# Memory output of a perceiver layer: sums within half blocks on TensorE, mean square as a column per token

**Profile.** How to read it: one execution, slowest core, us unless ns; L and a number is a source line. 1 busy time by engine, 2 the same in 40 slices (tenths; PEclk the granted TensorE clock), 3 DMA queues, 4 the chain that set the end, 5 groups by cost and what they waited for, 6 DMA issues and landing times. The chain is left out here.

```text
span 1418.3 us, 36550 instructions
## 1 busy us (share of the span) xinstructions
PE 1259.0 (89%) x14690; PEld 868.7 (61%) x14690; DVE 950.7 (67%) x2129; ACT 666.0 (47%) x1336; POOL 174.8 (12%) x226
## 2 busy tenths in 40 slices
PE   4799999999999999999579689981489999999997
PEld 2477777777777777777445467760346566666564
DVE  8566666666666666665569577767756666666665
ACT  5466666666666566666266322111134434343443
POOL 2322222222222222210000000100000000000000
PEclk9899999999999999999789799985689999999999
DMA  5534433433444443322200000000143444434342
GB/s 171 150 95 118 118 99 87 111 105 99 116 111 102 119 109 95 96 61 46 66 1 1 1 1 1 1 1 0 28 136 111 122 116 117 118 115 126 107 129 71
DMA packets 56629, 119.65 MB, mean 84 GB/s; under 512 B 13808, under 2 KB 27376, under 8 KB 56496
## 3 DMA queue, kind: packets, MB, share of 16 engines
q1 hardware_dynamic: 56496, 117.74, 30.3%
HBM read 74.94 MB, written 1.84 MB: 54 GB/s over the span
## 5 line engine op out<-in xcount | busy, mean ns | idle before, releaser
L477 DVE TENSOR_REDUCE mx<-bank 128x1 f32<-128x384 f32 (+1 forms) x512 | 283.4, 569 | 133.3 <-PE bank L605 132.5
L605 PE MATMUL bank<-kT,qblk 96*128 96x384 f16 (+1 forms) x512 | 172.3, 339 | 15.9 <-issue 11.2
L628 PE MATMUL bank<-qblk,kT 98*128 98x128 f16 (+1 forms) x1664 | 177.6, 219 | 9.2 <-ACT weights_room L378 6.8
L289 POOL TENSOR_TENSOR ctx<-rows_room,ctx 128x384 f16<-128x384 f32 (+1 forms) x128 | 121.1, 950 | 426.7 <-DVE ctx L466 417.2
L628 PEld LDWEIGHTS bank<-qblk,kT 98*128 98x128 f16 (+1 forms) x1664 | 125.1, 99 | 59.7 <-ACT qblk L383 9.6
L1906 ACT ACTIVATE hidh<-hid 128x512 f16<-128x512 f32 x96 | 60.4, 629 | 197.9 <-DVE hid L1949 197.9
L378 ACT ACTIVATE rows_room<-bank 128x384 f32<-128x384 f32 (+1 forms) x256 | 131.4, 515 | 38.7 <-PE bank L628 38.4
L378 ACT ACTIVATE weights_room<-bank 128x384 f32<-128x384 f32 (+1 forms) x256 | 129.7, 514 | 36.6 <-PE bank L628 35.7
L591 PE MATMUL bank<-wkvh,ctx 128*128 128x256 f16 (+1 forms) x832 | 145.1, 275 | 0.0
L471 DVE SCALAR_TENSOR_TENSOR kl<-bank,bk_scaled,kh 128x384 f16<-128x384 f32 (+1 forms) x128 | 80.7, 632 | 75.4 <-ACT kh L360 74.9
L585 PE MATMUL bank<-ctx,wkvh 128*128 128x384 f16 (+1 forms) x512 | 109.9, 337 | 10.5 <-POOL ctx L289 10.2
(11 more groups left out here) (290 smaller groups left out, 2132.9 us busy)
## 6 DMA issues: line engine op xcount, KB each, us to landing
rows_room<-in_ctxT_dram SPq DMA_DIRECT2D x32, 800.5 KB, 5.1
kT<-kh SPq DMA_DIRECT2D x256, 100.1 KB, 2.6
cw<-cw_rows SPq DMA_DIRECT2D x192, 128.0 KB, 2.6
kT<-kl SPq DMA_DIRECT2D x128, 100.1 KB, 2.6
wgu<-in_guT_dram SPq DMA_DIRECT2D x48, 256.0 KB, 2.7
wd<-in_downT_dram SPq DMA_DIRECT2D x48, 128.0 KB, 2.6
q_rows<-v SPq DMA_DIRECT2D x24, 64.0 KB, 2.0
ctx<-in_x_dram SPq DMA_DIRECT2D x1, 1024.0 KB, 6.0
```

The costliest lines, as they stand in the source:

```text
L289: pool.tensor_tensor(ctx_hl[u][1][:, j, c0:c0 + w], raw[:, j, c0:c0 + w], ctx_hl[u][0][:, j, c0:c0 + w], ALU.subtract).then_inc(ctx_low, 1)
L477: dve.tensor_reduce(mx[:, h, p, n:n + 1], score[n % 2][:, 0:COLS[n][1]], AX.X, ALU.max).then_inc(mx_done, 1)
L605: pe.matmul(score[n % 2][:, 0:w], qblk[u][0:STACK, g, :, :].rearrange("p h q -> p (h q)"), kT[u][0:STACK, g, c0:c0 + w], start=True, stop= ...
L628: ins = pe.matmul(keyed[n % 2][0:rows, s * P:(s + 1) * P], kT[u][:, g, m0:m0 + rows], qblk[u][:, g, :, :].rearrange("p h q -> p (h q)"), s ...
```

**Old kernel.**

| What | before |
|---|---|
| median of three runs | 1418.53 us |
| the profiled execution's own time | 1420.01 us |
| its span | 1418.3 us |
| TensorE busy | 1259.0 us (89%) |
| VectorE busy | 950.7 us (67%) |
| ScalarE busy | 666.0 us (47%) |
| mean granted TensorE clock | 0.951 |
| 960.0 to 1010.3 us: TensorE, VectorE, ScalarE busy | 12.71, 38.08, 6.45 us |
| granted clock in that stretch | 0.57 |

**Reference program.**

```python
def step(carry, inp):
    ...
    upd_n = (surprise > 0.7).astype(x.dtype)
    nS = nS + upd_n * (nu_t - nS) * 0.1
    out_f = jnp.einsum('bq,bqv->bv', q_t, fH)
    out_s = jnp.einsum('bq,bqv->bv', q_t, sH)
    out_t = pw_t[:, 0:1] * out_f + pw_t[:, 1:2] * out_s + pw_t[:, 2:3] * nS
    return (fH, sH, nS), out_t
_, outs = jax.lax.scan(step, init, xs)
of = jnp.swapaxes(outs, 0, 1)
of = of * jax.lax.rsqrt(jnp.mean(of * of, axis=-1, keepdims=True) + 1e-6)
x = x + (of * norm_w) @ Wo              # norm_w (128,), Wo (128, 256)
x = x + ffn(layernorm(x))               # router over 64 experts, top 8
```

**Modification.**

- Instead of subtracting each contribution from `m.out` on VectorE, the kernel makes all eight of them into buffers of their own, and TensorE adds `m.out` and the eight contributions in PSUM by products with the identity, in two halves of eight sequences, written in the order sequence, group, step. The copy of `m.out` no longer changes the sign, and the sum is subtracted from the gate's result.
- The squares are made by ScalarE, for half of the tokens at a time. Their sum is a product with the squares as weights and one column of ones: one value per token on the tokens' partitions, in place of a row on all partitions.
- `norm_w` is multiplied into `Wo`. The projection takes the outputs before their normalisation, and the factor, 1 over the root by Sqrt and reciprocal, is applied with the residual sum.
- Roots, residual sums, statistics and layer norm run by halves of the tiles; transposed tiles are copied by ScalarE except for two.

```diff
@@ -1447,7 +1447,7 @@
 
             def copy_outs(n):
                 act.wait_ge(o_ready, n + 1)
-                act.activation(m.out[:, 0, n * P:(n + 1) * P], outb[n % 2][:, 0:P], ACT.Copy, scale=-1.0).then_inc(o_read, 1)
+                act.activation(m.out[:, 0, n * P:(n + 1) * P], outb[n % 2][:, 0:P], ACT.Copy).then_inc(o_read, 1)
 
             copy_base(0, 0)
             for n in range(NB):
@@ -1571,102 +1571,146 @@
                                       sig4[:, n, t, :].unsqueeze(1).unsqueeze(1).broadcast_to([P, 2, 2, BATCH]), ALU.mult
                                       ).then_inc(w_ready, 1)
                     dve.wait_ge(w_ready, T + 1)
-            dve.wait_ge(o_read, NB)
-            out3 = m.out[:, 0, :].rearrange("p (g r) -> p g r", g=GROUPS)
-            w_half = w[:, :, 0, :, :, :].rearrange("p x n (h t) b -> p x (n h) (t b)", t=HALF)
+
+
+def memory_output(nc, io, c, t, m, f, s, w, bank):
+
+
+
+    half_sum, half_sq, half_tiles = bank[4:6], bank[6:8], TILES // 2
+    COLS_H = TOK // 2
+    with ExitStack() as ctx:
+        def sem(name):
+            return ctx.enter_context(nc.semaphore(name))
+
+        tmp = ctx.enter_context(nc.sbuf_tensor("mo_tmp", [P, TOK], F32))
+        keep = ctx.enter_context(nc.sbuf_tensor("mo_keep", [P, TOK], F32))
+        eps = ctx.enter_context(nc.sbuf_tensor("mo_eps", [P, 1], F32))
+        rms = ctx.enter_context(nc.sbuf_tensor("mo_rms", [P, TILES], F32))
+        dve_done, later_ready, added, combined = sem("o_dve_done"), sem("o_later_ready"), sem("o_added"), sem("o_combined")
+        squared, summed, rooted, consts = sem("o_squared"), sem("o_summed"), sem("o_rooted"), sem("o_consts")
+        projected, var_ready, y_ready, turned = sem("o_projected"), sem("o_var_ready"), sem("o_y_ready"), sem("o_turned")
+        block = ctx.enter_context(nc.Block())
+
+        DVE_TILES = (5, 7)
+
+        def group(h):
+            return slice(half_tiles * h, half_tiles * (h + 1))
+
+        def half(a, h):
+            return a[:, COLS_H * h:COLS_H * (h + 1)]
+
+        def batches(a, h):
+            return a.rearrange("p g (t b) -> p g t b", b=BATCH)[:, :, :, BATCH // 2 * h:BATCH // 2 * (h + 1)]
+
+        def turned_tile(n):
+            return (t.yT[:, :, n * P:(n + 1) * P], bank[n][:, 0:DM].rearrange("p (j q) -> p j q", j=CI))
+
+        @block.vector
+        def _(dve):
+            done = Tally(dve_done)
+
+            def then(ins):
+                dve.wait_ge(dve_done, done.inc(ins))
+
+            dve.memset(eps[:, :], 1e-6).then_inc(consts, 1)
+            dve.tensor_scalar(w.o[:, :], w.o[:, :], w.norm[:, 0:1], None, ALU.mult).then_inc(consts, 1)
+            w_half = s.w_rows[:, :, 0, :, :, :].rearrange("p x n (h t) b -> p x (n h) (t b)", t=HALF)
             for d in range(HALF):
-                later_out = s.later_out[d % 2]
                 span = (HALF - d) * BATCH
                 i0 = PAIR_O.index((0, d)) * BATCH
                 for x in range(2):
-                    done.inc(dve.tensor_tensor(later_out[:, x, :, 0:span], f.co[:, x, :, i0:i0 + span], w_half[:, x, :, 0:span],
-                                               ALU.mult))
-                own = out3[:, :, d * BATCH:HALF * BATCH]
-                for x in range(2):
-                    dve.wait_ge(dve_done, done.n)
-                    done.inc(dve.tensor_tensor(own, own, later_out[:, x, :, 0:span], ALU.subtract))
-            dve.wait_ge(dve_done, done.n)
-
-
-def memory_output(nc, io, c, t, m, w, bank):
-
-
-    with ExitStack() as ctx:
-        def sem(name):
-            return ctx.enter_context(nc.semaphore(name))
-
-        tmp = ctx.enter_context(nc.sbuf_tensor("mo_tmp", [P, TOK], F32))
-        keep = ctx.enter_context(nc.sbuf_tensor("mo_keep", [P, TOK], F32))
-        dve_done, sq_ready, summed, rooted = (sem("o_dve_done"), sem("o_sq_ready"), sem("o_summed"),
-                                                    sem("o_rooted"))
-        normed, projected, var_ready, std_ready = sem("o_normed"), sem("o_projected"), sem("o_var_ready"), sem("o_std_ready")
-        y_ready, turned, moved = sem("o_y_ready"), sem("o_turned"), sem("o_moved")
-        block = ctx.enter_context(nc.Block())
-
-        @block.vector
-        def _(dve):
-            done = Tally(dve_done)
-
-            def then(ins):
-                dve.wait_ge(dve_done, done.inc(ins))
-
-
-            by_batch = [a.rearrange("p (t b) -> p b t", b=BATCH) for a in (m.sig[:, :], m.out[:, 0, :])]
-            then(dve.tensor_scalar(tmp[:, :].rearrange("p (b t) -> p b t", b=BATCH), by_batch[0], 0.7, 0.1, ALU.is_gt, ALU.mult))
+                    dve.tensor_tensor(s.later[d][:, x, :, :], f.co[:, x, :, i0:i0 + span], w_half[:, x, :, 0:span], ALU.mult
+                                      ).then_inc(later_ready, 1)
+            by_batch = m.sig[:, :].rearrange("p (t b) -> p b t", b=BATCH)
+            then(dve.tensor_scalar(tmp[:, :].rearrange("p (b t) -> p b t", b=BATCH), by_batch, 0.7, 0.1, ALU.is_gt, ALU.mult))
             then(dve.tensor_scalar(keep[:, :], tmp[:, :], -1.0, 1.0, ALU.mult, ALU.add))
             then(dve.memset(keep[:, :].rearrange("p (b t) -> p b t", t=STEPS)[:, :, 0], 0.0))
             then(dve.tensor_tensor(m.nu[:, :], m.nu[:, :], tmp[:, :], ALU.mult))
             then(dve.tensor_tensor_scan(tmp[:, :], keep[:, :], m.nu[:, :], 0.0, ALU.mult, ALU.add))
             then(dve.tensor_tensor(tmp[:, :], tmp[:, :], m.pw2[:, :], ALU.mult))
-            then(dve.tensor_tensor(tmp[:, :].rearrange("p (b t) -> p b t", b=BATCH),
-                                   tmp[:, :].rearrange("p (b t) -> p b t", b=BATCH), by_batch[1], ALU.add))
-            dve.tensor_tensor(m.sig[:, :], tmp[:, :], tmp[:, :], ALU.mult).then_inc(sq_ready, 1)
-
             for h in range(2):
-                dve.wait_ge(summed, h + 1)
-                done.inc(dve.tensor_scalar(keep[:, 512 * h:512 * h + 512], bank[h][:, :], 1.0 / DS, 1e-6, ALU.mult, ALU.add))
-            dve.wait_ge(dve_done, done.n)
-            dve.sem_inc(sq_ready, 1)
-
-            dve.wait_ge(rooted, 2)
-            dve.scalar_tensor_tensor(out=tmp[:, :], in0=tmp[:, :], scalar=w.norm[:, 0:1], in1=keep[:, :],
-                                     op0=ALU.mult, op1=ALU.mult).then_inc(normed, 1)
-            for n in range(TILES):
-                dve.wait_ge(projected, n + 1)
-                last = done.inc(dve.tensor_tensor(t.x[:, n, :], bank[n][:, 0:DM], t.x[:, n, :], ALU.add))
-            dve.wait_ge(dve_done, last)
-            last = row_stats(dve, t, t.x, done)
-            dve.wait_ge(dve_done, last)
-            dve.sem_inc(var_ready, 1)
-            dve.wait_ge(std_ready, 1)
-            last = normalise(dve, t, t.y, t.x, done)
-            dve.wait_ge(dve_done, last)
-            dve.sem_inc(y_ready, 1)
-            for n in range(TILES):
+                dve.wait_ge(added, h + 1)
+                dve.tensor_tensor(half(tmp, h), half(tmp, h), half_sum[h][:, :], ALU.subtract).then_inc(combined, 1)
+            for h in range(2):
+                own = range(half_tiles * h, half_tiles * (h + 1))
+                dve.wait_ge(rooted, h + 1)
+                then(dve.reciprocal(rms[:, group(h)], rms[:, group(h)]))
+                for n in own:
+                    dve.wait_ge(projected, n + 1)
+                    last = done.inc(dve.scalar_tensor_tensor(out=t.x[:, n, :], in0=bank[n][:, 0:DM], scalar=rms[:, n:n + 1],
+                                                             in1=t.x[:, n, :], op0=ALU.mult, op1=ALU.add))
+                dve.wait_ge(dve_done, last)
+                for n in own:
+                    last = done.inc(dve.bn_stats(t.stat[:, n, :], t.x[:, n, :]))
+                dve.wait_ge(dve_done, last)
+                for n in own:
+                    last = done.inc(dve.bn_aggr(t.mv[:, n, :], t.stat[:, n, :]))
+                dve.wait_ge(dve_done, last)
+                dve.tensor_scalar(t.var[:, group(h)], t.mv[:, group(h), 1], EPS_LN, None, ALU.add).then_inc(var_ready, 1)
+            dve.wait_ge(later_ready, 2 * HALF)
+            for h in range(2):
+                dve.wait_ge(rooted, 2 + h + 1)
+                then(dve.reciprocal(t.rstd[:, group(h)], t.std[:, group(h)]))
+                for n in range(half_tiles * h, half_tiles * (h + 1)):
+                    dve.tensor_scalar(t.y[:, n, :], t.x[:, n, :], t.mv[:, n, 0:1], t.rstd[:, n:n + 1],
+                                      ALU.subtract, ALU.mult).then_inc(y_ready, 1)
+            for n in DVE_TILES:
                 dve.wait_ge(turned, n + 1)
-                dve.tensor_copy(t.yT[:, :, n * P:(n + 1) * P],
-                                bank[n][:, 0:DM].rearrange("p (j q) -> p j q", j=CI)).then_inc(moved, 1)
+                dst, src = turned_tile(n)
+                dve.tensor_copy(dst, src)
 
         @block.scalar
         def _(act):
-            act.wait_ge(sq_ready, 2)
-            act.activation(keep[:, :], keep[:, :], ACT.Ln).then_inc(rooted, 1)
```

(90 more changed lines are left out.)

**Effect.** The kernel now needs 1.1% less time.

The changed kernel took 1402.92 us (median of four runs, 1401.59 to 1405.50) against 1418.47 us before: a ratio of 0.9893, 95% interval 0.9876 to 0.9911. The profiled execution is the fastest of the four: 1401.59 us, span 1399.9 us against 1418.3 us. The experiments ran on two chips. On the one of the first four the kernel before took 1422.12 us (median of 21 runs) and the changed kernel 1401.62 us, a ratio of 0.9867 (0.9846 to 0.9887); on the one of the last two the kernel before took 1420.11 us (median of 7).

A forecast was written before the change was run, and what follows sets the result against it. VectorE was taken to set the pace: gate's end 974.5, then 0.7, 3.5, 3.4, 6.8, 1.5 and a microsecond for handovers, about 991.5 instead of 1010.3. That is 18.5 us less: 1400 us, range 1397 to 1406.

The forecast's parts named there:

- the sums hide behind VectorE: After the scan: TensorE's sums of 6144 columns end near 973, before VectorE ends multiplications and gate at about 974.5.
- Ln, Exp and their table load go too: In the memory output's normalisation: Ln, Exp and their table load are removed; no separate size given.
- later stages shift unchanged: Stages behind the memory output: they start about 18.5 us sooner and keep their own times.

**Why the prediction was right, and where it missed.**

**The main cause: the chain through VectorE between scan and routing became 19.7 us shorter.** The memory output took 49.98 us before and 30.31 after (30.20 in a second trace), while the span fell from 1418.3 to 1399.9 us. The prediction had this stage end 31.2 us behind the scan's last copy (991.5 less 960.3), and forecast 1400 us with a range of 1397 to 1406. The median was 1402.92 us, so range and direction held. That the stage's end was forecast at 991.5 and stands at 991.61 is partly luck: VectorE took 13.2 us from the scan's last copy to the gate's end, where 14.2 were forecast, and the scan's last copy came 1.0 us later in this trace.

**Where the 19.7 us come from.** With only the sums moved to TensorE the stage fell by 7.3 us (the kernel took 1416.65 us, on a chip where the kernel before took 1422.12), since eight subtractions and a strided sum left VectorE. With the new tail alone (mean square as a column per token, factor applied with the residual sum, halves) it fell by 10.4 us (1413.06 us on the same chip). Of the remaining 2 us 1.8 are shown to be the clock: the kernel with the tail alone did its first projections and sums of squares at TensorE's lower level, in 2.04 and 1.70 us, the changed kernel in 1.10 and 0.95. When products that nothing reads kept TensorE busy in the tail-only kernel, the same rows fell to 1.10 and 0.95 us and the stage from 39.56 to 37.74 us. Working by halves is the small part of the tail: taking all eight tiles at a time cost 1.15 to 1.26 us of the stage.

**The step "the sums hide behind VectorE" held, but without the reserve that was forecast.** The prediction had the rise of the clock after 3.4 us of sums and their end 1.5 us ahead of the gate's. In the trace the granted clock was 0.50 for about 5 us (0.50 from 961.6 to 966.3, and up again at about 966.7), the sums took 13.1 us where 11.9 were forecast, and they ended at 974.73 with VectorE's subtraction already running on the first half. VectorE had no wait; in the kernel with the sums alone, where it starts without scaling the weights first, it waited 0.34 us. The Trainium skill, "TensorE: Matmul & The Clock Gate", section "What's actually happening", says that the point at which the clock rises varies from run to run. No such variation shows for these sums: in two traces of the changed kernel and one each of the kernels without halves in the tail, with the sums alone and with one state's sums left out, the granted clock of stretches of half a microsecond puts the rise 4.9 to 5.1 us behind the first sum each time.

**The step that was not in the prediction: the sums also serve the products behind them.** It priced two projections, the sums of squares and the root together at about 3.5 us, without saying at which clock. They took 4.0 us behind the first half's sum (974.61 and half of 1.28, so 975.25, to 979.22, the reciprocal included), with the clock high. With the sums of one state left out, TensorE stood idle for 5.09 us ahead of the projections, the clock fell back, and the stage grew to 32.27 us: less work, 2 us more. That kernel took 1406.82 us against 1401.62 us of the changed kernel on the same chip; in its trace routing took 25.20 us, 3.3 more than in that of the changed kernel there, and that this comes from the missing sums is not shown.

**The step "Ln, Exp and their table load go too" was wrong about table loads.** Before, the stage had three loads of 1.28 us: those at 973.75 and 991.81 ran while the function that they served still waited, and one, for Exp at 989.44, lay on the chain. After, one is left, and it lies on the chain too: the load for the root that replaces Ln and Exp stands between the first sum of squares and the first root (977.41 to 978.69). The Trainium skill, "ScalarE: Activation LUTs", section "What ACT_TABLE_LOAD costs", gives about 1283 ns for the load and about 1380 ns for a drain with it. The load agrees with the 1.28 us here; the trace has the root's own instruction start at 978.71, 0.02 us behind the load, so no such drain shows. Nor does it in the kernel before, where Ln ended at 989.43 and Exp started at 990.74, 1.31 us later, with a load in between.

**The step "later stages shift unchanged" failed.** Routing took 21.89 us before and 23.04 in the changed kernel's trace. The router's 32 small products ran at a granted clock of 1.00 in 3.76 us before; after, the clock fell while they ran and they took 4.91 us. The whole range was seen: 3.75 us in a second trace of the changed kernel, 7.06 us with routing at 25.2 us in one trace each of the five kernels with parts of the change. So routing took up to 3.3 us more or less with the same instructions; at least 1.15 us of that came without any edit. The two traces of the changed kernel differ by 3.6 us, of which 1.15 are routing's, 2.8 lie ahead of the scan's end and only 0.1 in the changed stage. The medians lie 15.55 us apart, 4.1 us less than the 19.67 us of the stage. The traced pair shows 1.3 us of this (up to the scan's last copy +0.99, routing +1.15, experts -0.87); and in the eight traces the scan's last copy stands anywhere from 958.52 to 964.27 us. Part of the distance between 1400 forecast and 1402.92 measured is of this kind; how much cannot be said, since the median execution was not traced.

**What stays open.** What decides whether TensorE's clock rises ahead of the router was not found. With the new tail alone and products that nothing reads up to the projections, TensorE had 6.34 us without work ahead of the transposes, and in the trace the router's products took 7.06 us. But the changed kernel had the same gap, 6.35 us, and the clock rose during its transposes. So five kernels with a slow router against two traces of the changed kernel with a faster one may be a matter of the moment or of the kernel. For the kernel with the useless products the times speak for the moment: the traced execution is the longest of four, and two others, with spans of 1403.4 and 1404.1 us, are shorter than the 1406.7 us that its stage, a routing of 25.2 us and the shortest other stretches of all traces add up to (an estimate).

**What to carry to other kernels.**

Work that is moved to an idle engine has two effects to look for: what it takes off the chain, and what it does to that engine's clock for the small products that come next. Here the second was worth about 2 us of 19.7, and cutting the moved work nearly in half made the stage 2 us longer. When a chain of small steps sets the time, price each step at both clock levels, look for a table load ahead of each new function, and do not count on the stages behind it to shift unchanged.

**What was not expected of the hardware.**

- TensorE's granted clock was back at 0.50 after 5.09 us without work (projections in 2.05 us) and still high after 0.72 us (1.10 us).
- The router's same products of 64 columns (32 instructions) took 3.75 us at a granted clock of 1.00, 7.06 us at 0.50, and 4.91 us when it fell while they ran: two traces of one unchanged kernel differed by 1.16 us in them.
- In the kernel with TensorE kept busy up to the projections, the granted clock stayed at 0.50 through all 7.1 us of the router's products, though TensorE counts as busy for 7.05 of them and for the 3.68 us of transposes shortly before. Busy time by the profile did not bring it up there.
- ScalarE's table load (1.28 us) was started only after the wait of the root it serves was over, at 977.41, though ScalarE had been idle for 0.85 us. In the kernel before, two loads ended 13.3 and 9.5 us ahead of the function that they served.
